# A fused cross-attention and ternary feed-forward layer: w2 and two Q projections placed elsewhere, and another order of the last steps

## The diff under test

w2 is loaded whole, after the reciprocals of batch 0 have landed, and is quantised further back in VectorE's order of the next turn. Half of the Q projection of batch 2 goes directly behind the first scores of batch 0, and all of that of batch 3 between and behind the first scores of batch 1. For batches 4 to 7 the turned x has `S1` in place of `FF`. The product of Wo with the first batch comes behind the turn of the maxima. In the last turns the squares come behind the exponentials, the hidden rows of batch 6 lie in the buffers of Wq and Q, VectorE's steps are reordered and partly split by token, and `run_on` issues extra TensorE products whose results are not used.

```diff
+        h_next = [wq_sb[:].rearrange("p k n -> p (k n)"),
+                  Q[:].rearrange("p g r t -> p (g r t)").bitcast(F32)[:, 0:INNER]]
+        def h_of(b, tok):
+            if b == B - 2:
+                return h_next[tok]
+            return h_last[:, tok, :] if b == B - 1 else h[:, tok, :]
...
+        def x_front(a):
+            return S1[:, :, :] if a > 3 else front_of(a)
...
@@ sync: numerators_last, body
-                for r in range(2):
+                for r in range(2 if j == 0 else R):
...
                     query_parts(w)
+                if at_start(f):
+                    layer_rows()
...
                     reciprocals(c)
-                if at_start(c):
-                    layer_rows()
...
@@ gpsimd
-            def second_weights(half):
-                if half == 0:
-                    pool.wait_ge(S["w_step"], 2)
-                else:
-                    pool.wait_ge(S["rows_in1"], 16 * ROW_LOADS * 2)
-                for n in range(2 * half, 2 * half + 2):
+            def second_weights():
+                pool.wait_ge(S["w_step"], 2)
+                pool.wait_ge(S["rec_in"], 16 * PIECES)
+                for n in range(4):
                     cols = slice(2048 * n, 2048 * n + 2048)
                     pool.dma_start(work[:, cols], w2[:, cols]).then_inc(S[f"w2_chunk{n}"], 16)
...
-                if at_start(c):
-                    second_weights(0)
...
-                if at_start(c):
-                    second_weights(1)
...
+                if c is not None:
+                    residual(c)
                 if at_start(c):
-                    divide(c)
-                    residual(c)
-                elif c is not None:
-                    residual(c)
+                    second_weights()
+                if c is not None:
                     divide(c)
...
@@ tensor
+            def run_on(bank, count):
+                for _ in range(count):
+                    pe.matmul(bank, identb[:], identb[:].unsqueeze(1).broadcast_to([P, 4, P]), start=True, stop=True)
...
@@ turn_x
-                wait_for(pe, S["silu_made"], 8 * (a - 3))
-                wait_for(pe, S["out_made"], 2 * (a - 4))
+                if a > 3:
+                    pe.wait_ge(S["max_made"], 16 * (a - 2) + 14)
...
@@ body_of
-                w = next_front(a) if c != 0 else None
+                w = next_front(a) if c > 1 else None
                 if w is not None:
                     turn_x(w)
-                if f is not None:
+                if f is not None and not at_start(f):
                     project_out(f, 0, c)
-                if c is not None:
-                    turn_max(c)
-                if at_start(c) or at_start(f):
-                    weight_sum(c)
+                turn_max(c)
+                if at_start(f):
+                    project_out(f, 0, c)
                 if at_start(c):
-                    project_q(2)
+                    weight_sum(0)
+                    project_q(2, (2, 3))
...
+                    if at_start(f) and g == 2:
+                        weight_sum(1)
...
-                    if at_start(c) and n in (3, 5, 7, 9):
-                        output_bias((n - 3) // 2)
+                    if at_start(c):
+                        if 1 <= n <= 4:
+                            output_bias(n - 1)
+                        if n == 8:
+                            turn_x(3)
+                        if n in (10, 12, 14, 15):
+                            project_q(3, ((10, 12, 14, 15).index(n),))
...
@@ last_body_of
                     project_out(f, 1, c)
+                    run_on(S1w[:, 0:512], 7)
+                    pe.wait_ge(S["out_made"], 2 * t)
...
+                        if g < 2:
+                            run_on(FF[:, 1, :], 3)
...
+                        if g == 7:
+                            layer_1(f, 0, None)
+                    for n in range(1, 4):
+                        layer_1(f, n, None)
                     for n in range(4):
                         turn_hq_last(t, n)
-                    for n in range(4):
-                        layer_1(f, n, None)
+                    layer_1(f, 4, None)
+                    layer_1(f, 5, None)
                     project_out(c, 0, None)
                     project_out(c, 1, None)
-                    for n in range(4, 8):
-                        layer_1(f, n, None)
+                    layer_1(f, 6, None)
+                    layer_1(f, 7, None)
                     layer_2_last(t, 0)
...
-                    for tok in range(TT):
-                        turn_hq_last(t, 2 * tok)
-                        turn_hq_last(t, 2 * tok + 1)
-                        layer_2_last(t, tok)
+                    run_on(PVw[:, 0:512], 24)
+                    turn_hq_last(t, 0)
+                    turn_hq_last(t, 1)
+                    run_on(PVw[:, 0:512], 8)
+                    layer_2_last(t, 0)
+                    run_on(PVw[:, 0:512], 6)
+                    turn_hq_last(t, 2)
+                    turn_hq_last(t, 3)
+                    layer_2_last(t, 1)
...
@@ batches
                 for n in range(16):
                     scores_1(0, n, masked)
-                turn_x(2)
+                    if n == 12:
+                        turn_x(2)
+                project_q(2, (0, 1))
...
@@ scalar: last_body, body
                         exps(c, n)
-                        if n in (1, 3):
-                            squares(t, n // 2)
...
+                    squares(t, 0)
+                    squares(t, 1)
                     numerators_last(0)
-                    numerators_last(1)
...
                 if at_start(c):
-                    weight_abs_sum(1)
+                    turned_x(3)
+                    queries(3, 0)
+                    weight_abs_sum(1, (0, 1))
+                    queries(3, 1)
+                    weight_abs_sum(1, (2, 3))
...
@@ vector: last_hidden, last_values, body
                 turn_1_last(f)
+                shift(t, 0)
+                spread_last(t, 1)
+                gain(t, 1)
+                maximum_2(t, 0)
+                shift(t, 1)
+                maximum_2(t, 1)
                 residual_2(t - 1, 0)
-                spread_3(t)
-                for tok in range(TT):
-                    gain(t, tok)
-                    shift(t, tok)
-                maximum_2(t, 0)
-                residual_2(t - 1, 1)
                 power_2(t)
-                maximum_2(t, 1)
...
                 scale_last(t, 0)
-                residual_2(t - 1, 0)
-                residual_2(t - 1, 1)
                 shift(t, 1)
                 turn_2_last(t, 0)
                 turn_2_last(t, 1)
+                maximum_2(t, 1)
                 power_last(t, 1)
-                maximum_2(t, 1)
+                residual_2(t - 1, 0)
...
-                if at_start(f):
-                    quantise_weight(1, w2t[:].rearrange("p k n -> p (k n)"))
...
                     quantise_1(f)
                     bias_scale(f)
+                if at_start(f):
+                    weight_scale(1)
+                    quantise_weight(1, w2t[:].rearrange("p k n -> p (k n)"))
...
                     turn_1(f)
+                if at_start(f):
+                    quantise_weight_end(1, w2t[:].rearrange("p k n -> p (k n)"), "w2_done")
```

More of the change, by code:

```diff
@@ L198, in build, with second_sum @@
         first_half = slice(0, 64)
+        def second_sum(t, tok):
+            return FF[:, tok, :] if t == B - 1 else S0w[:, 512 * tok:512 * tok + 512]
         def turned_hq_ps(t, n):
@@ L684, in project_q @@
                 pe.wait_ge(S["xnT_made"], a + 1)
+                if a > 3:
+                    pe.wait_ge(S["silu_made"], 8 * (a - 3))
+                    wait_for(pe, S["out_made"], 2 * (a - 4))
                 to = front_of(a)
@@ L890, in turn_hq_last @@
                 tok, half = n // 2, n % 2
-                source = h_last_low if t == B - 1 else h_low
-                pe.wait_ge(S["hs_made"], 2 * t + tok + 1)
+                pe.wait_ge(S["hs_made"], 2 * t + tok + 1 + (t == B - 1 and n == 3))
                 if t > B - 3:
@@ L896, in turn_hq_last @@
                     last = pe.transpose(turned_hq_ps(t, n).bitcast(BF16)[:, k * P:(k + 1) * P],
-                                        source[:, tok, (8 * half + k) * P:(8 * half + k + 1) * P], identb[:])
+                                        low_of(t, tok)[:, (8 * half + k) * P:(8 * half + k + 1) * P], identb[:])
                 last.then_inc(S["hqT_ps"], 1)
             def layer_2_last(t, tok):
-                pe.wait_ge(S["hqT_made"], 4 * t + (2 * tok + 2 if t == B - 1 else 4))
-                if t > B - 3:
+                pe.wait_ge(S["hqT_made"], 4 * t + (2 * tok + 1 if t == B - 1 else 4))
+                if t == B - 2:
                     pe.wait_ge(S["out_made"], 2 * t + tok - 1)
+                elif t == B - 1 and tok == 0:
+                    pe.wait_ge(S["silu_made"], 8 * B)
                 for k in range(KI):
```

(67 more changed lines are left out.)

75 lines of the change are left out of this document (41 added, 34 removed).

## The computation

```python
# x (8, 256, 512), ctx (8, 256, 512); 32 query heads in 8 groups, head size 16, inner size 2048
xn = layernorm(x)
q, k, v = xn @ Wq.T + bq, ctx @ Wk.T + bk, ctx @ Wv.T + bv      # k, v: 8 heads
x = x + softmax(mask(q @ k / 4)) @ v @ Wo.T + bo
xn = layernorm(x)
h = gelu(silu(bitlinear(xn, w1, b1)))                # bitlinear: rms norm, rows quantised to 8 bits,
h = layernorm(h) * ln_g + ln_b                       # w = clip(round(w / mean|w|), -1, 1) * mean|w|
x = x + bitlinear(h, w2, b2)
```

## The kernel as it stood

| | before |
|---|---|
| time, median of 3 (lowest to highest) | 606.82 us (604.75 to 607.72) |
| profiled execution: time, span | 606.96 us, 605.0 us |
| busy: TensorE, VectorE, ScalarE, GpSimd | 86%, 81%, 58%, 23% |
| mean granted TensorE clock | 0.937 |
| chain that ended last: PE, DVE, ACT, issue, DMA | 55%, 18%, 8%, 8%, 7% |

### One profiled run, no edit

How to read it: one execution, slowest core, us unless ns; L and a number is a source line. 1 busy time by engine, 2 the same in 40 slices (tenths; PEclk the granted TensorE clock), 3 DMA queues, 4 the chain that set the end, 5 groups by cost and what they waited for, 6 DMA issues and landing times.

```text
span 605.0 us, 8894 instructions
## 1 busy us (share of the span) xinstructions
PE 518.1 (86%) x3352; PEld 287.3 (47%) x3374; DVE 491.8 (81%) x728; ACT 351.7 (58%) x424; POOL 136.4 (23%) x105
## 2 busy tenths in 40 slices
PE   4977968889989999999999999999869987797556
PEld 4854514563555455635573556355415532343322
DVE  4689907895799888988899789978996888738894
ACT  1224591129567855694759575857187748478630
POOL 5103030300620152015210611301140113203130
PEclk9985997799989999999999999999979998889788
DMA  6796796636514532365135502651136120200001
GB/s 195 262 245 263 247 297 204 230 118 170 122 42 152 162 92 70 125 168 122 61 119 171 125 30 82 181 127 36 41 94 136 38 76 6 51 0 1 35 35 38
DMA packets 32994, 72.17 MB, mean 119 GB/s; under 512 B 7167, under 2 KB 14529, under 8 KB 29950
## 3 DMA queue, kind: packets, MB, share of 16 engines
q1 hardware_dynamic: 31222, 67.06, 37.9%
q0 software_dynamic: 576, 4.19, 2.0%
q10 hardware_dynamic: 1152, 0.31, 0.3%
HBM read 46.50 MB, written 20.61 MB: 111 GB/s over the span
## 4 chain that ended last, share of the span: by engine, by line
PE 55%; DVE 18%; ACT 8%; issue 8%; DMA 7%; POOL 2%; SPq 1%; ACTq 0%; DVEq 0%
PE FF L870 8%; DVE negm L1363 7%; PE FF L688 6%; PE FF L919 6%; PE PV L810 5%; ACT PT L1090 5%; PE S L751 5%; PE PV L793 5%; PE S L777 4%; DMA K<-neg_d 2%; DMA num<-o_raw 2%; PE PV L751 2%; PE S L906 2%; PE FF L872 2%; POOL st L491 2%
## 5 line engine op out<-in xcount | busy, mean ns | idle before, releaser
L1090 ACT ACTIVATE PT<-S 128x1024 f32<-128x1024 f32 x128 | 123.4, 1032 | 19.1 <-PE S L777 18.7
L1363 DVE TENSOR_REDUCE negm<-S 128x4 f32<-128x1024 f32 x88 | 105.6, 1214 | 28.8 <-PE S L751 27.4
L777 PE MATMUL S<-Q,K 100*128 100x512 bf16 x256 | 73.5, 390 | 22.4 <-ACT PT L1090 19.3
L870 PE MATMUL FF<-w1t,xqT 128*128 128x512 bf16 x242 | 64.5, 387 | 9.5 <-ACT work L1121 4.2
L793 PE MATMUL PV<-PT,vaug 128*32 128x256 f32 x1024 | 70.0, 392 | 0.6 <-ACT PT L1090 0.6
L751 PE MATMUL S<-K,Q 97*128 97x256 bf16 x352 | 58.0, 294 | 12.7 <-DMA K<-neg_d 6.8
L1121 ACT ACTIVATE work<-FF,s 128x512 f32<-128x512 f32 x56 | 38.4, 687 | 41.5 <-PE FF L872 41.5
L810 PE MATMUL PV<-wo_sb,num 128*128 128x512 f32 x128 | 59.7, 612 | 1.3 <-DVE negm L1363 1.3
L1363 DVE TENSOR_REDUCE negm<-PV 128x4 f32<-128x1024 f32 x40 | 48.7, 1218 | 5.7 <-PE PV L751 5.3
L751 PEld LDWEIGHTS S<-K,Q 97*128 97x128 bf16 x352 | 34.6, 103 | 38.2 <-DVE negm L1363 10.1
L688 PE MATMUL FF<-xnT,wq_sb 128*128 128x256 f32 x224 | 51.4, 389 | 0.0
(11 more groups left out here) (197 smaller groups left out, 862.2 us busy)
## 6 DMA issues: line engine op xcount, KB each, us to landing
Q<-q_d SPq DMA_DIRECT2D x15, 768.0 KB
q_d<-part SPq DMA_DIRECT2D x8, 768.0 KB, 3.6
x_sb<-in_x SPq DMA_DIRECT2D x8, 512.0 KB, 3.8
ctx_sb<-in_ctxT SPq DMA_DIRECT2D x8, 512.0 KB, 4.1
work<-in_w SPq DMA_DIRECT2D x4, 1024.0 KB, 12.8
q_d<-part SPq DMA_DIRECT2D x8, 512.0 KB, 2.8
work<-in_w POOLq DMA_DIRECT2D x4, 1024.0 KB, 6.4
xb_sb<-in_x SPq DMA_DIRECT2D x8, 512.0 KB, 4.2
```

The source lines that it names most:

```text
L777: last = pe.matmul(where, K[0:ROWS_2, g, kt * P:(kt + 1) * P], Q[0:ROWS_2, g, 2 * pair:2 * pair + 2, :], start=not masked, stop=True)
L870: pe.matmul(FF[:, n % 2, :], xqT[:, k, t * P:(t + 1) * P], w1t[:, k, cols], start=(k == 0), stop=False)
L1090: act.activation(PT[:, n % PT_SLOTS, :, :], ST[n % 2][:], ACT.Exp, scale=0.25).then_inc(S["pt_made"], 1)
L1363: dve.tensor_reduce(negm[:, t, R * g:R * g + R], RING_1[n % 3][:], AX.X, ALU.max, negate=True).then_inc(S["max_made"], 1)
```

## Expected

A chain across engines, no single engine, was taken to bound start and end, with the middle close to TensorE's own time. Start minus 8, middle minus 3, end minus 11: 606.8 minus 22, about 585 us, range 573 to 597.

## Measured

New time over old: 0.9564, so faster.

The changed kernel took 580.05 us (median of 4, 579.08 to 581.34) against 606.87 us on the same chip; the ratio is 0.9564, 95% interval 0.9531 to 0.9598 (ratios here and below are taken over all runs of both kernels, not from the two medians). The prediction was 585 us, 573 to 597.

What follows compares the result with a forecast made beforehand.

Steps and rivals of the forecast that it cites:

- both, with 8 us: Before batch 1's second scores: w2's quantisation (first pass 4.40 us) and a Q projection both leave that place, about 8 us.
- The rows of batch 1: At the start: TensorE's 6.8 us idle for batch 1's rows should mostly go with w2 issued later, say 5 us.
- Half a Q projection moved from ahead of batch 0's second scores into the wait for its maxima: At the start: half of the 8.53 us Q projection leaves the path before batch 0's second scores, worth about 3 us.
- What is given back at the start: At the start: costs of moved work, about 3 us for the projection and about 5 us for the quantisation.
- The Q projection in the first scores of batch 1: Given back at the start: the projection entering batch 1's first scores costs about 3 us.
- The quantisation in the values stage: Given back at the start: three passes, an estimated 11 us, crowd VectorE ahead of the layer input, about 5 us.
- The middle: Middle batches: the turn of x, with its own bank, loses its 1.0 us wait in four batches; minus 3 us.
- The end: At the end: squares behind exponentials, fewer ScalarE-issued transfers, separate buffer, new VectorE order and added products; minus 11 us.
- The first SiLU of batch 6: At the end: later squares, half the ScalarE-issued transfers and a separate buffer bring batch 6's SiLU 6 us forward.
- the 11.9 us that TensorE waited for exponentials: At the end: TensorE waits 11.9 us for exponentials, mostly because an older batch's squares stand between them.
- the prediction gave them 1 us: At the end: the clock of 0.81 in the last 47 us leaves perhaps 1 us to the added products.
- The case that was feared: Late w2's sums hold ScalarE before batch 1's exponentials, quantisation costs all 11 us, added products hinder the tail: 612 us.

## Afterwards

### Why the prediction was nearly right, and where its terms were off

**The main cause.** In the kernel before, two queues filled the stretch from the last row maximum of batch 1 to its first exponential side by side: TensorE with a Q projection between two halves of the output projection (20.39 of 22 us busy), VectorE with the quantisation of w2 (19.87 of 22 us). The change takes both out at once, and the stretch falls from 21.3 to 12.9 us, the largest single step of the gain. With the projection alone put back it is 22.6 us (590.77 us in all); with w2's early load and quantisation put back and the projection left at its new place, 23.5 us (599.72 us, against 589.29 us with the early load alone). In both, part of it is a lower granted clock, 0.84 and 0.78 in the stretch against 1.00. Either part alone brings the whole stretch back, so in this surrounding neither move alone would have gained the 8.4 us. The prediction named both, with 8 us, and that was right.

**The rows of batch 1: right, 5 us forecast, 4.4 measured** (first row maximum of batch 1, beyond the 3.4 us below). TensorE's wait for the rows, which are read back from DRAM, fell from 6.8 to 1.2 us; with w2's load back at its early place, and nothing else undone, it is 7.0 us, the last transfer takes 15.46 us again (at most 8.7 us in the changed kernel: issued at 76.3, products from 85.0), and the kernel 589.29 us. The transfers of w2 are issued by GpSimd and those of the rows by SP, and still the one delays the other. The Trainium skill (Trainium Kernel Development and Optimization, Key Constraints) says that transfers issued from the SP, ACT and POOL queues all run on the same 16 DMA engines and interleave; the run with the early load agrees, 15.46 us for that transfer.

**Half a Q projection moved from ahead of batch 0's second scores into the wait for its maxima: 3 us forecast, 3.4 measured, not tried by itself.** The first exponential of batch 0 comes at 64.7 instead of 68.1 us. Of this, 0.5 us stand already at the last maximum of batch 0 (55.9 instead of 56.4 us), so 2.9 us lie in the piece that the half projection left.

**What is given back at the start: wrong, 8 us forecast, 2.0 measured.** This is the term that failed: moved work was put on the path at its new place, where it ran beside another engine's work.

The Q projection in the first scores of batch 1, the stage in which VectorE takes that batch's row maxima, was to cost 3 us. The stage grew by 0.7 (20.5 us against 19.8), and with the projection alone moved out of it again it took 20.7 us. Its busy time (start and end, length, then TensorE, weight loads, VectorE, ScalarE, GpSimd, then granted clock, DMA share, GB/s):

```profile
85.90:106.60 20.70, 15.07 (x76) 8.65 (x74) 19.43 (x18) 1.22 (x2) 7.08 (x6) 0.77 0.59 182
```

VectorE's maxima, 19 of 21 us, set its length in both kernels. The stage's TensorE time of 17 of 21 us seems to leave no room for a projection, but it was taken at a granted clock of 0.74; with the added products and without the idle time ahead the clock was 1.00, and the stage held 18.49 us of TensorE with the whole projection in it. Both counted: with w2 loaded early, and so 7.0 us of waiting ahead, the stage with the projection ran at 0.82 and took 23.7 us. Had the rows stayed late, the 3 us would not have been far off.

The quantisation in the values stage, that of batch 1's exponentials and values, was to cost 5 us and cost nothing there. Two of its three passes moved in, 4.49 and 4.43 us; the third, 2.3 us, stood in that stage before. First exponential of batch 1, first SiLU of batch 0, last row maximum of batch 2, kernel before, then kernel after (start us, us, engine, line, what):

```profile
134.64 3.78 ACT L1090 ACTIVATE PT<-S 128x1024 f32<-128x1024 f32 x4
...
154.77 0.69 ACT L1121 ACTIVATE work<-FF,s 128x512 f32<-128x512 f32 x1
...
173.47 1.21 DVE L1363 TENSOR_REDUCE negm<-S 128x4 f32<-128x1024 f32 x1
```

```profile
119.07 3.77 ACT L1136 ACTIVATE PT<-S 128x1024 f32<-128x1024 f32 x4
...
139.19 0.69 ACT L1170 ACTIVATE work<-FF,s 128x512 f32<-128x512 f32 x1
...
157.89 1.22 DVE L1416 TENSOR_REDUCE negm<-S 128x4 f32<-128x1024 f32 x1
```

The SiLU starts 20.1 us behind the exponential in both kernels, and the last maximum ends 40.0 us behind it in both. Busy time by stretch, kernel before, then kernel after: first from the exponential to the SiLU, then from that maximum to the first exponential of batch 2.

```profile
134.60:154.70 20.10, 18.47 (x181) 6.90 (x180) 11.50 (x28) 18.29 (x21) 5.35 (x4) 1.00 0.67 172
...
174.70:192.70 18.00, 17.70 (x76) 12.34 (x75) 17.23 (x21) 9.28 (x16) 2.75 (x1) 1.00 0.35 123
```

```profile
119.10:139.20 20.10, 18.59 (x184) 7.21 (x183) 18.19 (x30) 18.32 (x22) 0.00 (x0) 1.00 0.86 275
...
159.10:178.50 19.40, 19.40 (x77) 13.08 (x76) 17.74 (x23) 9.29 (x15) 2.74 (x1) 0.92 0.32 113
```

VectorE was busy for 11.50 of the 20.1 us before and for 18.19 after: the passes filled its idle time. Sizing them as 5 us on the path, without asking how idle VectorE was there, was the mistake. The other 1.3 us of what was given back (first exponential of batch 1 to that of batch 2: 58.1 us before, 59.4 after) lie behind that stage, in 19.4 instead of 18.0 us at a granted clock of 0.92 instead of 1.00. With the quantisation put back early this piece still took 19.2 us (clock 0.93), and with the quantisation late and only the squares of the last turns put back it took 18.0 us (clock 1.00). So the 1.3 us are not the quantisation's; what lowered the clock there is open.

**The middle: wrong, minus 3 us forecast, plus 0.6 measured.** The turn of x, given a PSUM bank of its own, lost its wait as forecast, but the wait moved on. What TensorE waited for from 180 to 425 us, kernel before, then kernel after:

```profile
PE FF L677 <- DVE x L1602: 3.1, 3, 1.0
```

```profile
PE FF L731 <- DVE rest L1389: 3.0, 3, 1.0
```

Three waits of 1.0 us ahead of the turn of x became three waits of 1.0 us ahead of the K projection, which needs the remainders of the queries; in VectorE's order these stand behind the norm of an older batch, which waits 2.75 us for a power on GpSimd. One batch takes 62.5 us in both kernels (first exponential of batch 3 to that of batch 4: 255.3 to 317.8, then 241.1 to 303.7 us). The prediction saw the wait and not the second chain of equal length beside it. This is read from the traces; no run moved that norm.

**The end: nearly right, 11 us forecast, 12.1 measured (116.8 to 104.7 us), partly for another reason.** The first SiLU of batch 6, counted from the last maximum of batch 7, was to come 6 us sooner and came 6.3 us sooner (38.4 to 32.1 us). But the 11.9 us that TensorE waited for exponentials were read as mostly the cost of the squares of an older batch; 6.9 of them stand ahead of batch 6's exponentials and stay (7.4 us after), and only 4.8 us lie behind 488 us. With the squares put back between the exponentials alone, the end is 2.0 us longer; with the hidden rows of batch 6 put back into the shared buffer alone, 4.0 us; without the extra products alone, 2.5 us (one traced execution each), where the prediction gave them 1 us. These do not add up to 12.1 us, and the rest was not tried by itself. The traces show where one part of it lies: the first step of the last norm, whose sum of squares comes from ScalarE, had to wait for VectorE. Kernel before, then kernel after, in order of time (start us, us, engine, line, what):

```profile
566.51 2.00 ACT L1136 ACTIVATE work<-PT,st 128x2048 bf16<-128x2048 f32 x1 [0.30 <-POOL st L491]
...
572.91 0.69 DVE L1590 TENSOR_SCALAR work<-S 128x1024 bf16<-128x1024 int16 x1 [0.16 <-PE S L896]
573.52 0.14 DVE L1503 TENSOR_SCALAR st<-st 128x1 f32<-128x1 f32 x1
```

```profile
546.94 2.00 ACT L1185 ACTIVATE work<-PT,st 128x2048 bf16<-128x2048 f32 x1 [0.30 <-POOL st L510]
...
548.89 1.29 DVE L1644 TENSOR_SCALAR work<-S 128x1024 bf16<-128x1024 int16 x2 [0.20 <-PE S L916]
550.09 0.14 DVE L1556 TENSOR_SCALAR st<-st 128x1 f32<-128x1 f32 x1
```

The step came 5.0 us after ScalarE's sum before (568.51 to 573.52) and 1.2 us after it now (548.94 to 550.09), because VectorE is done sooner with the turned rows of batch 6.

By the marks of the two traces the start gave 6.2 us more than forecast and the end 1.1 us more, and the middle 3.6 us less; that makes 25.7 us instead of 22. The misses run against each other, so part of the closeness is luck. The medians differ by 26.8 us, so the time came out 5 us under the forecast. The case that was feared, w2 landing so late that ScalarE's sums hold up batch 1's exponentials, did not come with the change as a whole; with the Q projection put back behind those sums it did, and the stretch took 27.3 us.

### What to carry to other kernels

Where two engines fill the same stretch, price a move by the engine that is left, and expect nothing from half of it: here both the Q projection and the quantisation had to leave for 8.4 us, and a wait that was removed in the middle came back ahead of the K projection. Work moved to where its engine is idle need not cost its length: 8.9 us of quantisation cost nothing where VectorE had been busy for 11.50 of 20.1 us. The Trainium skill (Perfetto Trace Analysis, Optimization Strategy) says that where the most-contended engine changes over time, interleaving those regimes may help; the two kernels agree: with VectorE and ScalarE as busy as before (491.8 and 491.1 us, 351.7 and 351.4 us) the span fell by 25.7 us.

### What the runs showed of the hardware that was not expected

TensorE's granted clock gave back more than was counted. Batch 1's first scores held 18.49 us of TensorE at 1.00 with a whole Q projection more, where they had held 17.06 us at 0.74; with that projection alone put back elsewhere they ran at 0.77 and took 20.7 us, as long as with it (20.5). At the end, extra products whose results are not used raised the granted clock from 0.89 to 0.97 and shortened the end by 2.5 us (107.2 to 104.7 us, one traced execution each).

Putting back one part of a set of moves can cost more than the set gained. With the Q projection back and ScalarE's sums of the late w2 ahead of its copy the kernel took 597.69 us, and with w2 loaded and quantised early beside the moved projection 606.49 us, as much as the kernel before (ratio 0.9998), though the end of the change was still in it.
